# Stacking high and low rows into one product, and moving small work between engines, in a two-layer graph transformer kernel

### What does this kernel compute?

```python
# layer 1, graph part: attention over edges, twice (8 heads, then 1)
h = (x @ W).reshape(n, H, C)
alpha_s = jnp.einsum('nhc,hc->nh', h, a_s)
alpha_d = jnp.einsum('nhc,hc->nh', h, a_d)
logits = jax.nn.leaky_relu(alpha_s[src] + alpha_d[dst], NEG_SLOPE)
alpha = _segment_softmax(logits, dst, n)
out = jax.ops.segment_sum(h[src] * alpha[:, :, None], dst, num_segments=n)
...
# layer 1, mix: softmax(q) (softmax(k)^T v), then W_out
# both layers, experts (16 and 8 of width 64, two per node, with capacity):
probs = jax.nn.softmax(xf @ Wr + br, axis=-1)
topk_p, topk_i = jax.lax.top_k(probs, K)
...
h = act(x_e @ W1[e] + b1[e])
y = sum over the kept experts of gate[e] * (h @ W2[e] + b2[e])
```

### Which lines change?

The rounded part and the rest of a table now lie on one tensor: the rounded part from partition 0, the rest from partition 32, zeros between. The selector has its 0/1 pattern at both places, and one product over 32+k rows replaces two products over k rows. The expert bias of layer 1 is stacked three high (rows from 0, 32 and 64) in the same way, and one product replaces three. ScalarE rounds the row maxima before it copies the second tile of values. GpSimd, not ScalarE, rounds the v1 weights. The first block of k1 is computed in two halves, one after the broadcasts of the maxima. The second tile's router logits of layer 0 come after the first up-projection block. One of the small attention weight products (column chunk 3 of w2t) moves from before the first attention to before the second.

```diff
-        b_down_hi = sb("b_down_hi", [EXPERTS[1], D], f32r)
-        b_down_lo = sb("b_down_lo", [EXPERTS[1], D], f32r)
+        LOW = 32
+        b_down = sb("b_down", [2 * LOW + EXPERTS[1], D], f32r)
...
-        rows_hi = sb("rows_hi", [EXPERTS[0], 2, N], f32r)
-        rows_lo = sb("rows_lo", [EXPERTS[0], 2, N], f32r)
...
+        stacked = sb("stacked", [2 * LOW + EXPERTS[1], 2, N], f32r)
+        alT, mT, gateT = stacked[:, 1, :], stacked[:, 0, :], stacked[:, 1, :]
...
+            then(nc.gpsimd.memset(stacked[:, :, :].bitcast(f32), 0.0))
+            then(nc.gpsimd.memset(b_down[:, :].bitcast(f32), 0.0))
...
-            fill(spread[:, :, :, :], 0, [[-2, 8], [-1, 2], [0, FF]], 1)
+            for p in (0, LOW):
+                fill(spread[p:p + EXPERTS[0], :, :, :], 0, [[-2, 8], [-1, 2], [0, FF]], 1)
...
             w = Weight("v1")
             for c in range(C):
-                pool.wait_ge(w_high, 2 * C + c + 1)
+                pool.wait_ge(*arrived(w.unit(c)))
+                then(nc.gpsimd.tensor_copy(high[c], w.at(c)))
                 nc.gpsimd.tensor_tensor(w.low(c), w.at(c), high[c].bitcast(f32), ALU.subtract).then_inc(v_low, 1)
...
+            act.wait_ge(mT_full, 1)
+            copy(mT[0:2 * H, :], bank[2][0:2 * H, 0:N]).then_inc(mT_rounded, 1)
             hx_part(1)
-            act.wait_ge(mT_full, 1)
-            copy(mT_hi[:, :], bank[2][0:2 * H, 0:N]).then_inc(mT_rounded, 1)
-            for c in range(C):
-                weight_high(Weight("v1"), c, c)
...
-            go(V.tensor_copy(b_down_hi[:, :], b_down1))
+            go(V.tensor_copy(b_down[0:EL, :], b_down1))
+            V.tensor_copy(b_down[LOW:LOW + EL, :], b_down1).then_inc(b_down_ready, 1)
...
-            def selected(dst, selector, rows_hi, rows_lo):
+            def selected(dst, selector, rows):
 
-                mm(dst, selector, rows_hi, start=True, stop=False)
-                return mm(dst, selector, rows_lo, start=False, stop=True)
+                return mm(dst, selector, rows, start=True, stop=True)
...
+            pe.wait_ge(sum_made, 2)
+            pe.wait_ge(xT_ready[1], 2)
+            up("up0", 0, 1)
             logits(7, 0, 1, (1,))
-            pe.wait_ge(sum_made, 2)
-            up("up0", 0, 4)
+            up("up0", 1, 4)
...
-            attention_weights(7, 1)
-            attention_weights(7, 3).then_inc(wa_full, 1)
+            attention_weights(7, 1).then_inc(wa_full, 1)
...
-            k_of("k1", k_full, 2, (0,))
+            k_of("k1", k_full, 2, (0,), range(0, 2))
...
             target_rows(0)
             target_rows(1)
+            k_of("k1", k_full, 2, (0,), range(2, C))
             k_of("k1", k_full, 2, (1,))
...
-            attention_weights(7, 2).then_inc(wa_full, 1)
-            xT_made(3, x1g, (0, 1))
+            xT_made(3, x1g, (0, 1), (0,))
+            attention_weights(7, 2)
+            xT_made(3, x1g, (0, 1), (1,))
+            attention_weights(7, 3).then_inc(wa_full, 1)
...
-                g_hi, g_lo = gateT_hi[0:EXPERTS[1], cols], gateT_lo[0:EXPERTS[1], cols]
-                mm(dst, g_hi, b_down_hi[:, :], start=False, stop=False)
-                mm(dst, g_hi, b_down_lo[:, :], start=False, stop=False)
-                mm(dst, g_lo, b_down_hi[:, :], start=False, stop=False)
+                mm(dst, gateT[:, cols], b_down[:, :], start=False, stop=False)
```

More of the change, by code:

```diff
@@ L107, in gps_two_layers @@
         before = sb("before", [P, P])
-        pick = sb("pick", [2 * H, 2 * H, P], f32r)
-        spread = sb("spread", [EXPERTS[0], 8, 2, FF], f32r)
+        pick = sb("pick", [LOW + 2 * H, 2 * H, P], f32r)
+        spread = sb("spread", [LOW + EXPERTS[0], 8, 2, FF], f32r)
         headmask = sb("headmask", [P, C, H])
@@ L167, in gps_two_layers @@
         al = sb("al", [P, T, 2 * H])
-        rows_hi = sb("rows_hi", [EXPERTS[0], 2, N], f32r)
-        rows_lo = sb("rows_lo", [EXPERTS[0], 2, N], f32r)
-        alT_hi, alT_lo = rows_hi[:, 1, :], rows_lo[:, 1, :]
-        mT_hi, mT_lo = rows_hi[:, 0, :], rows_lo[:, 0, :]
-        gateT_hi, gateT_lo = rows_hi[:, 1, :], rows_lo[:, 1, :]
+        stacked = sb("stacked", [2 * LOW + EXPERTS[1], 2, N], f32r)
+        alT, mT, gateT = stacked[:, 1, :], stacked[:, 0, :], stacked[:, 1, :]
         mx = sb("mx", [P, T, H])
@@ L250, in gps_two_layers @@
         waT_full, waT_ready = sem("waT_full"), sem("waT_ready")
+        gate_copied = sem("gate_copied")
         w_high, w_low, v_low = sem("w_high"), sem("w_low"), sem("v_low")
@@ L356, in _ @@
             then(nc.gpsimd.memset(spread[:, :, :, :].bitcast(f32), 0.0))
-            fill(spread[:, :, :, :], 0, [[-2, 8], [-1, 2], [0, FF]], 1)
+            for p in (0, LOW):
+                fill(spread[p:p + EXPERTS[0], :, :, :], 0, [[-2, 8], [-1, 2], [0, FF]], 1)
             then(nc.gpsimd.memset(pick[:, :, :].bitcast(f32), 0.0))
-            nc.gpsimd.affine_select(out=pick[:, :, :], in_=pick[:, :, :].bitcast(f32), compare_op=ALU.not_equal,
+            fill(pick[0:2 * H, :, :], 0, [[-1, 2 * H], [0, P]], 1)
+            low = pick[LOW:LOW + 2 * H, :, :]
+            nc.gpsimd.affine_select(out=low, in_=low.bitcast(f32), compare_op=ALU.not_equal,
                                     fill=1.0, base=0, pattern=[[-1, 2 * H], [0, P]], channel_multiplier=1)\
@@ L441, in gateT_part @@
                 act.wait_ge(gateT_full, L + 1)
-                copy(gateT_hi[0:EXPERTS[L], :], bank[b][0:EXPERTS[L], 0:N]).then_inc(gateT_rounded, 1)
+                copy(gateT[0:EXPERTS[L], :], bank[b][0:EXPERTS[L], 0:N]).then_inc(gateT_rounded, 1)
+                if L:
+                    act.wait_ge(gateT_rounded, L + 1)
+                    copy(gateT[2 * LOW:2 * LOW + EXPERTS[1], :], gateT[0:EXPERTS[1], :].bitcast(f32))\
+                        .then_inc(gate_copied, 1)
             def steps_part(j0, j1):
@@ L503, in alT_part @@
                 act.wait_ge(alT_full, g + 1)
-                copy(alT_hi[0:k, :], bank[b][0:k, 0:N]).then_inc(alT_rounded, 1)
+                copy(alT[0:k, :], bank[b][0:k, 0:N]).then_inc(alT_rounded, 1)
             def exp_weights(j):
@@ L538, in _ @@
             act.wait_ge(wa_full, 2)
-            copy(wa[:, 1:C:2, 2 * H:A2], bank[7][:, 0:C * A2].rearrange("p (c n) -> p c n", c=C)[:, 1:C:2, 2 * H:A2])\
-                .then_inc(wa_ready, 1)
+            copy(wa[:, 1, 2 * H:A2], bank[7][:, A2 + 2 * H:2 * A2]).then_inc(wa_ready, 1)
             alT_part(0, 6)
@@ L568, in _ @@
             elu(0, (1,))
+            xT_part(3, 0)
             act.wait_ge(wa_full, 3)
-            copy(wa[:, 2, 2 * H:A2], bank[7][:, 2 * A2 + 2 * H:3 * A2]).then_inc(wa_ready, 1)
-            xT_part(3, 0)
+            copy(wa[:, 2:C, 2 * H:A2], bank[7][:, 0:C * A2].rearrange("p (c n) -> p c n", c=C)[:, 2:C, 2 * H:A2])\
+                .then_inc(wa_ready, 1)
             act.wait_ge(kinv_ready, 1)
@@ L593, in _ @@
             act.wait_ge(mT_full, 2)
-            copy(mT_hi[0:1, :], bank[6][0:1, 0:N]).then_inc(mT_rounded, 1)
+            copy(mT[0:1, :], bank[6][0:1, 0:N]).then_inc(mT_rounded, 1)
             for s in range(T):
@@ L826, in gateT_part @@
                 dve.wait_ge(gateT_rounded, L + 1)
-                V.tensor_tensor(gateT_lo[0:E, :], bank[b][0:E, 0:N], gateT_hi[0:E, :].bitcast(f32), ALU.subtract)\
+                V.tensor_tensor(gateT[LOW:LOW + E, :], bank[b][0:E, 0:N], gateT[0:E, :].bitcast(f32), ALU.subtract)\
                     .then_inc(gateT_ready, 1)
@@ L884, in _ @@
             dve.wait_ge(b_down_in, 16)
-            go(V.tensor_copy(b_down_hi[:, :], b_down1))
+            EL = EXPERTS[1]
+            go(V.tensor_copy(b_down[0:EL, :], b_down1))
+            V.tensor_copy(b_down[LOW:LOW + EL, :], b_down1).then_inc(b_down_ready, 1)
             settle()
-            V.tensor_tensor(b_down_lo[:, :], b_down1, b_down_hi[:, :].bitcast(f32), ALU.subtract)\
+            V.tensor_tensor(b_down[2 * LOW:2 * LOW + EL, :], b_down1, b_down[0:EL, :].bitcast(f32), ALU.subtract)\
                 .then_inc(b_down_ready, 1)
@@ L961, in _ @@
                                        walk_hi[:, t, :].bitcast(f32), ALU.mult, ALU.subtract).then_inc(walk_ready, 1)
-            dve.wait_ge(b_down_ready, 1)
+            dve.wait_ge(b_down_ready, 2)
             for t in range(T):
@@ L1050, in alT_part @@
                 dve.wait_ge(alT_rounded, g + 1)
-                V.tensor_tensor(alT_lo[0:k, :], bank[b][0:k, 0:N], alT_hi[0:k, :].bitcast(f32), ALU.subtract)\
+                V.tensor_tensor(alT[LOW:LOW + k, :], bank[b][0:k, 0:N], alT[0:k, :].bitcast(f32), ALU.subtract)\
                     .then_inc(alT_ready, 1)
@@ L1102, in _ @@
             dve.wait_ge(mT_rounded, 1)
-            V.tensor_tensor(mT_lo[:, :], bank[2][0:2 * H, 0:N], mT_hi[:, :].bitcast(f32), ALU.subtract)\
+            V.tensor_tensor(mT[LOW:LOW + 2 * H, :], bank[2][0:2 * H, 0:N], mT[0:2 * H, :].bitcast(f32), ALU.subtract)\
                 .then_inc(mT_ready, 1)
@@ L1187, in _ @@
             dve.wait_ge(mT_rounded, 2)
```

(36 more changed lines are left out.)

### Where does the old version spend its time?

One profiled execution on the slowest core, in us unless ns is written; L12 is line 12 of the kernel. 1 busy time (PEld: TensorE's weight loads), 2 busy tenths in 40 slices (PEclk: granted clock), 3 DMA queues, 4 the chain that ended last, 5 costly groups with the idle time before them and its releaser, 6 DMA issues.

```text
span 206.8 us, 2816 instructions
## 1 busy us (share of the span) xinstructions
PE 200.2 (97%) x949; PEld 136.0 (66%) x949; DVE 141.2 (68%) x431; ACT 69.4 (34%) x163; POOL 31.2 (15%) x44
## 2 busy tenths in 40 slices
PE   6999999999999999999999999999989999999993
PEld 4786455676642889854476687889874464688641
DVE  3899799999866521469353949996954688946302
ACT  2538384224120211171211079950454122113200
POOL 3300020000134074000135056000300011110000
PEclk9999999999999889999999999999999999999999
DMA  5999899985033600046000000000029000000002
GB/s 171 329 408 360 171 407 414 409 355 172 38 78 128 204 0 0 0 166 240 3 0 0 2 3 0 0 0 3 0 62 340 4 0 3 2 0 0 0 0 101
DMA packets 8956, 23.64 MB, mean 114 GB/s; under 512 B 2408, under 2 KB 2408, under 8 KB 8944
## 3 DMA queue, kind: packets, MB, share of 16 engines
q1 hardware_dynamic: 8656, 23.42, 31.5%
q10 hardware_dynamic: 288, 0.07, 0.1%
HBM read 22.95 MB, written 0.52 MB: 114 GB/s over the span
## 4 chain that ended last, share of the span: by engine, by line
PE 92%; DVE 5%; POOL 1%; issue 1%; ACT 0%; POOLq 0%
PE bank L1268 14%; PE bank L1294 12%; PE bank L1386 11%; PE bank L1398 8%; PE bank L1305 7%; PE bank L1343 7%; PE bank L1441 4%; PE bank L1456 3%; PE bank L1349 3%; PE bank L1410 3%; PE bank L1282 2%; PE bank L1412 2%; PE bank L1411 2%; PE bank L1350 2%; PE bank L1520 2%; PE bank L1334 2%
## 5 line engine op out<-in xcount | busy, mean ns | idle before, releaser
L1294 PE MATMUL bank<-raw,xT 128*128 128x512 f32 x56 | 25.0, 594 | 0.0
L1386 PE MATMUL bank<-xT,raw 128*128 128x256 f32 x96 | 24.3, 406 | 0.0
L1398 PE MATMUL bank<-raw,ring 128*128 128x512 f32 x48 | 21.4, 594 | 0.0
L1386 PEld LDWEIGHTS bank<-xT,raw 128*128 128x128 f32 x96 | 18.8, 202 | 2.9
L332 POOL TENSOR_TENSOR rstd<-veps,minus_half 128x1 f32<-128x1 f32 x12 | 7.9, 659 | 79.5 <-DVE veps L635 56.5
L1294 PEld LDWEIGHTS bank<-raw,xT 128*128 128x128 f32 x56 | 10.2, 190 | 11.2 <-issue 11.0
L871 DVE TENSOR_SCALAR ring<-iota_bf,edges,radix 128x128 bf16<-128x128 bf16 x64 | 17.3, 305 | 0.0
L1398 PEld LDWEIGHTS bank<-raw,ring 128*128 128x128 f32 x48 | 8.9, 190 | 10.0 <-issue 9.9
L1305 PE MATMUL bank<-xT,raw 128*128 128x256 f32 x64 | 15.1, 386 | 0.2 <-DVE xT L666 0.2
L1343 PE MATMUL bank<-raw,yT 128*128 128x512 f32 x32 | 14.5, 594 | 0.0
L449 ACT ACTIVATE ring<-iota_bf,turn 128x256 bf16<-128x256 bf16 x32 | 13.2, 498 | 2.7 <-PE bank L1456 2.7
(11 more groups left out here) (286 smaller groups left out, 386.4 us busy)
## 6 DMA issues: line engine op xcount, KB each, us to landing
raw<-in_up SPq DMA_DIRECT2D x6, 512.0 KB, 8.9
raw<-in_down SPq DMA_DIRECT2D x6, 512.0 KB, 13.0
raw<-in_k SPq DMA_DIRECT2D x4, 512.0 KB, 5.8
raw<-in_q SPq DMA_DIRECT2D x4, 512.0 KB, 6.6
raw<-in_v SPq DMA_DIRECT2D x4, 512.0 KB, 7.5
raw<-in_out SPq DMA_DIRECT2D x4, 512.0 KB, 5.2
raw<-in_gat SPq DMA_DIRECT2D x4, 512.0 KB, 9.9
raw<-in_gnn SPq DMA_DIRECT2D x2, 512.0 KB, 10.5
```

The source lines that it names most:

```text
L1294: ins = mm(bank[banks[t]][:, :], xT_at(c, t), w.at(c), start=c == 0, stop=c == C - 1)
L1386: ins = mm(half(m // 2, m % 2), w.at(c, m * P, (m + 1) * P), xT_at(c), start=c == 0, stop=c == C - 1)
L1398: ins = mm(dst, hid[:, m, cols], w.at(m), start=m == 0 and not opened, stop=m == k - 1)
```

### How fast was the old version?

| | |
|---|---|
| median of 3 runs | 209.26 us (208.55 to 209.73) |
| the profiled execution's own time | 209.69 us |
| its span | 206.8 us |
| TensorE products | 200.2 us busy (97%), 949 |
| TensorE weight loads | 136.0 us (66%) |
| VectorE | 141.2 us (68%) |
| ScalarE | 69.4 us (34%) |
| GpSimd | 31.2 us (15%) |
| mean granted TensorE clock | 0.992 |

### What happened to the run time?

The kernel now needs 2.6% less time.

The kernel is faster: the changed kernel took 203.38 us (median of 4 runs, 202.73 to 203.81), the kernel before 208.91 us (median of 4 runs, its three and one more). The ratio is 0.974, with a 95% interval of 0.9703 to 0.9777. The forecast was 203.0.

The account below looks back on a forecast made before the run. TensorE was taken to bound the kernel nearly everywhere, busy 97% of the span. Terms 0.9 + 0.5 + 0.9 + 0.3 + 0.9 + 2.5 - 0.4 = 5.6 us gave 203.7; a possible clock saving made it 203.0, range 201.0 to 205.6.

Parts of the forecast that it names:

- the moved attention piece: Second attention: moving eight of sixteen two-column products out of the 1.85 us stretch gives 0.9 us, filling a wait for VectorE.
- the selectors: Selector fills: the prediction said only that the fills at the start fit in idle time, with no cost in its sum.
- A second product costs 0.12 us and a bias product 0.23; more rows are free: TensorE broadcasts and biases: a second, low product costs 0.12 us, a bias product 0.23; forty-eight rows cost what 16 do.
- 0.5 us at the second gate spread: Second gate spread, where TensorE sets the pace: four products go, paying in full, 0.5 us.
- 0.9 at the bias: Expert bias, where TensorE sets the pace: four bias products go, paying in full, 0.9 us.
- 0.3 in the second attention: Second attention: the chain of small steps passes on only 0.3 us of the saved products.
- 2.5 us in the first attention: First attention: 3.2 us of products go, VectorE paces the maxima, and v1 rounding leaves ScalarE; 2.5 us gained.
- 0.9 us at the first gate spread: First gate spread, where TensorE sets the pace: eight products go, paying in full, 0.9 us.
- 0.4 us for one more copy on VectorE: VectorE among the one-hots: one more copy of 0.41 us, entered in the sum as a cost of 0.4.
- GpSimd's value work ending near 132 us: GpSimd before the values' use: its 5.01 us of value work about doubles, ending near 132, just ahead of use.
- Even odds that the logits' new place avoids the half clock: Half-clock TensorE, about 3.3 us after small products: an up-projection block among them saves up to 1.6 us, even odds.

### Why was the prediction right in its sum and wrong in its parts?

The main cause of the gain is shown: TensorE makes one product over stacked rows where it made two or three. With the stacking alone the kernel took 201.70 us, 0.9666 of the kernel before (0.9635 to 0.9698). With the moves alone it took 208.26, 0.9974 (0.9941 to 1.0007). That the forecast of 203.0 us lies beside the measured 203.38 is in part luck. Two terms were too hopeful by 2.4 us together (the moved attention piece and the selectors), others too cautious by about 1, and the medians hold about 1 us that is in no term: half-clock spells, and time outside the profiled span.

- **A second product costs 0.12 us and a bias product 0.23; more rows are free.** Right. In the changed kernel eight products over 48 rows add 1.20 us and two over 72 rows 0.46.
- **Where TensorE paces, it pays in full: 0.5 us at the second gate spread, 0.9 at the bias, 0.3 in the second attention.** Measured in the chains with the stacking alone: 0.47, 1.33 and 0.35 us. The bias term was too small: its six products took 1.60 us before and the two that are left take 0.46, which is 1.14 us and not four times 0.23.
- **2.5 us in the first attention, because VectorE paces it and ScalarE's 2.18 us rounding of v1 stands in the way.** This step had the mechanism wrong, though the size came out near. The stacking alone, with v1 still rounded on ScalarE, took 2.86 us out of that stage. VectorE still waited 1.39 us for ScalarE there, but TensorE had key products to make meanwhile, and its chain has no gap. In the kernel before, too, the chain through this stage was TensorE products alone. With v1 put back on ScalarE in the changed kernel, VectorE's wait rose from 0.54 to 1.86 us, but the stage grew only from 27.89 to 28.20 us and the time was 203.67 against 203.38. The three moves there are worth nothing with the stacking: 28.50 us with the stacking alone, and 27.89 with the moves and with 0.74 us of attention products taken out, which is 28.63 for the same work. I read VectorE's idle time as TensorE's, and it was not.
- **0.9 us for the moved attention piece, free at its new place.** The 1.85 us stretch with the rows behind it shrank by 0.74 us. But 0.53 us came back: from the aggregation of the first attention to the rows of the second the changed kernel takes 23.88 us, and 23.35 with the stacking alone. With only this piece and the logits put back it takes 23.34, and with all the moves but no stacking 24.23 against 23.70 before, so the piece is the cause. ScalarE copies the piece's result before it scales the queries, so that scaling waits for it, and TensorE waited 0.31 us for what follows. The hole for TensorE was there; the engine behind it had none.
- **0.9 us at the first gate spread.** The products went (2.08 to 1.20 us), but the forecast put at nothing that the selectors are filled at two places now. GpSimd needs two more fills, 1.16 and 2.00 us, and the logits' later place starts the whole series 1.3 us later (75.19 us, against 73.86 with the logits put back), since it waits for the expert masks. It ended at 84.88 us and TensorE stood idle for 1.72. This is on the path in full: with the logits put back TensorE's products no longer waited (only their weight load did, 0.41 us), the kernel took 202.10 us, and the spans at full clock fell from 201.0 to 201.5 us to 199.3 and 199.4. With the selectors filled before the masks it took 202.04. With the stacking alone the four fills ended just in time, too, so it takes both, the extra fills and the late start. The forecast said of the fills only that those at the start fit in idle time, which they did.
- **Costs: 0.4 us for one more copy on VectorE, and GpSimd's value work ending near 132 us, just ahead of its use.** The copy doesn't show: the first router products started at 67.28 to 68.02 us in kernels with it and at 67.38 and 67.46 in the two without. GpSimd's work ended at 129.92 us, and no product waited for it.
- **Even odds that the logits' new place avoids the half clock.** Not borne out. The changed kernel had no spell at 71 us, but neither had the stacking alone, which keeps the old order, and the changed kernel's profiled execution had one at 87 to 91 us. With the moves alone, logits at their new place, five of ten runs had a mean clock of 0.992. The kernel before had a mean clock of 0.99 in 8 of 20 runs and 0.998 or more in 12. The page "TensorE: Matmul & The Clock Gate" of the Trainium skill says in its section "What's actually happening" that the place of the transition moves from run to run because the monitor does not start with the kernel. By that rule one profile can't credit an instruction order with a spell. The runs here agree: the same kernel's clock was 1.0 in some runs and 0.992 in others.

In numbers: I forecast 5.6 us and possibly up to 1.6 more for the clock. The stacking brought 5.9 us by the chains, the moves net about 0.1 (0.2 from the attention piece, less 0.1 from the three around the first attention), and the late selectors cost 1.7. That leaves 4.3, and the spans at full clock agree (205.1 to 205.8 us before, 201.0 to 201.5 after). The medians differ by 5.5. Most of the rest is time outside the span, which was 2.8 us on average in 20 runs of the kernel before and 1.9 in four of the changed one; what it goes to stays open. No kernel that was tried had a lower median than the stacking alone; the changed kernel with the logits put back is level with it at full clock (spans of 199.3 and 199.4 us, against 199.2 to 199.8).

### What carries over to other kernels?

Stacking the parts of a split operand along the contraction, with a doubled selector, halves the number of small products, and the added rows cost TensorE nothing. But the doubled selector is made by another engine, one fill for each place: ask when that engine starts, and what starts it. Before moving work off an engine because a second one waits for it, check that the engine that bounds the stage waits too: here VectorE's 1.3 us were worth 0.3 us of TensorE's. And run the parts of a bundle alone, as a good sum can hide a part that costs 1.7 us.

### What did the runs show of the hardware?

- GpSimd and VectorE hold each other up when they work at the same time. In the changed kernel GpSimd rounds a chunk of v1 in 0.60 us and subtracts in 1.28, but 1.07 and 1.62 beside VectorE's edge weights, whose two instructions took 1.82 us together instead of 1.28. With the selectors filled early, a VectorE cast of two columns took 1.45 instead of 0.17 us and ended with GpSimd's fill. The page "SBUF — State Buffer" of the Trainium skill states in "Who interferes with whom" that the two share a pair of ports under an exclusive lock, and that a VectorE instruction with two inputs in SBUF contends with a GpSimd instruction that reads SBUF. The trace agrees for the edge weights: they read two tensors from SBUF, and so does GpSimd's work on v1. The cast has one input; that it ended with the fill is seen, but no run shows why it waited.
- GpSimd's memset goes by the row length and not by the partitions: 48 partitions by 2,048 took 1.80 us, 16 partitions 1.79. A fill at a second place is a second instruction, and cost its 2.00 us again.
- The mean granted clock of one kernel, on unchanged code, was 1.0 in some runs and 0.992 in others. For the kernel before the spans differed by about 1 us, for the changed one with the logits put back by about 2 (199.3 and 199.4 against 201.3 and 201.5).
